# A transformer layer on eight cores: the first loads in another order, with V's weights in four pieces

**Profile.** How to read it: one execution, slowest core, us unless ns; L and a number is a source line. 1 busy time by engine, 2 the same in 40 slices (tenths; PEclk the granted TensorE clock), 3 DMA queues, 4 the chain that set the end, 5 groups by cost and what they waited for, 6 DMA issues and landing times.

```text
span 2296.7 us, 29891 instructions; the slowest of 8 cores (2288.5 to 2296.7 us)
## 1 busy us (share of the span) xinstructions
PE 2106.5 (92%) x9688; PEld 858.7 (37%) x9688; DVE 807.8 (35%) x1339; ACT 781.8 (34%) x1274; POOL 449.4 (20%) x605
## 2 busy tenths in 40 slices
PE   0998998898877888789999999999999999999999
PEld 0443222222222222234444444444444444444444
DVE  3643456555556544414322222222222222222222
ACT  1333886777999999401000000000000000000000
POOL 0000111341431444321111111111111111111111
PEclk9999999999999999999999999999999999999999
DMA  7433111110200000044444444445544444444446
GB/s 170 156 92 92 19 19 19 19 20 18 92 1 1 1 1 1 19 156 144 150 156 149 153 154 149 156 154 186 193 149 154 156 148 155 152 151 156 150 153 193
DMA packets 70803, 250.27 MB, mean 109 GB/s; under 512 B 8192, under 2 KB 8448, under 8 KB 68480
## 3 DMA queue, kind: packets, MB, share of 16 engines
q0 software_dynamic: 58608, 214.59, 29.9%
q1 hardware_dynamic: 12048, 33.76, 4.2%
HBM read 152.51 MB, written 8.39 MB: 70 GB/s over the span
## 4 chain that ended last, share of the span: by engine, by line
PE 77%; DVE 8%; ACT 6%; issue 5%; DMA 2%; POOL 1%; DVEq 0%; ACTq 0%; SPq 0%; POOLq 0%
PE pf L289 63%; PE pav L318 5%; ACT et L640 5%; PE ps L307 4%; PE ps L247 2%; DMA ring<-x 2%; PE ps L237 2%; DVE rm L448 1%; DVE qm L444 1%; DVE den L493 1%; DVE den L497 1%; DVE bias_s L415 1%; DVE num L495 1%; DVE q L436 1%; DVE bst L376 1%
## 5 line engine op out<-in xcount | busy, mean ns | idle before, releaser
L289 PE MATMUL pf<-q,ring 128*128 128x512 bf16 x4096 | 887.6, 379 | 21.7 <-DMA ring<-wf 21.0
L640 ACT ACTIVATE et<-ps,bias_s 128x512 bf16<-128x512 f32 x1024 | 620.2, 737 | 91.3 <-PE ps L309 87.8
L289 PEld LDWEIGHTS pf<-q,ring 128*128 128x128 bf16 x4096 | 401.0, 98 | 507.1 <-issue 25.6
L656 ACT ACTIVATE et<-pf,sg_s 128x512 f32<-128x512 f32 x128 | 87.9, 687 | 1196.5 <-PE pf L289 1196.5
L289 PE MATMUL pf<-fused,ring 128*128 128x512 bf16 x2048 | 443.3, 379 | 0.0
L677 POOL DMA_DIRECT2D ring<-wf x384 | 203.0, 529 | 1108.2 <-PE pf L289 1090.6
L318 PE MATMUL pav<-et,v_tm 128*128 128x512 bf16 x1024 | 312.0, 395 | 29.1 <-DVE den L497 16.5
L289 PEld LDWEIGHTS pf<-fused,ring 128*128 128x128 bf16 x2048 | 200.4, 98 | 241.6
L307 PE MATMUL ps<-q,k_fm 64*128 64x512 bf16 x512 | 203.4, 397 | 63.7 <-ACT et L640 63.2
L470 DVE SCALAR_TENSOR_TENSOR sqb<-et,pf 128x512 bf16<-128x512 f32 x128 | 88.0, 688 | 463.1 <-ACT et L656 463.1
L309 PE MATMUL ps<-q,k_fm 64*128 64x512 bf16 x512 | 206.2, 403 | 0.0
(11 more groups left out here) (93 smaller groups left out, 1029.0 us busy)
## 6 DMA issues: line engine op xcount, KB each, us to landing
ring<-wf POOLq DMA_DIRECT2D x384, 512.0 KB, 3.4
ring<-x SPq DMA_DIRECT2D x11, 1024.0 KB, 5.4
ring<-wqt POOLq DMA_DIRECT2D x16, 512.0 KB, 5.3
q<-x SPq DMA_DIRECT2D x5, 1024.0 KB, 4.8
x1a<-xt SPq DMA_DIRECT2D x1, 4096.0 KB, 20.3
x1b<-xt SPq DMA_DIRECT2D x1, 4096.0 KB, 18.1
yt<-x1a SPq DMA_DIRECT2D x16, 256.0 KB, 4.3
yt<-x1b SPq DMA_DIRECT2D x16, 256.0 KB, 4.2
```

The source lines that it names most:

```text
L289: ins = t.matmul(bank, w, rhs, start=(c == 0), stop=(c == n - 1))
L640: a.activation(et[:, (2 * n + s) % 10, :], sbank[2 * (n % 2) + s][:], AF.Exp, bias=bias_s[:, 2 * P + s:2 * P + s + 1], scale=0.125).then_i ...
L656: a.activation(th, fbank[GI[key] % 2][:], AF.Tanh, scale=sg_s[:, 16 * qt + it:16 * qt + it + 1]).then_inc(S["th"], 1)
```

**Timings so far.**

| | before |
|---|---|
| median of 3 runs | 2300.23 us (2297.6 to 2583.6) |
| profiled execution: time, span | 2298.22 us, 2296.7 us |
| spans of the 8 cores | 2288.5 to 2296.7 us |
| mean granted TensorE clock | 0.978 to 0.982 |
| busy: TensorE, VectorE, ScalarE, GpSimd | 92%, 35%, 34%, 20% |
| first transpose on TensorE | at 49.24 us |
| first V projection on TensorE | at 55.50 us |

**Task.**

```python
q, k, v = ln(x) @ Wq.T, ln(x) @ Wk.T, ln(x) @ Wv.T      # 2048, 512 and 512 wide
a_dot = softmax(q k^T / 8) v                            # by head, over 2048 keys
sigma_q = elu(q)                                        # in 4 groups of 512
a_mem = (sigma_q @ memory) / (sigma_q @ memory_norm)
w = sigmoid(memory_weight)
x = x + a_dot * (1 - w) + a_mem * w
h = ln(x)
x = x + ((silu((h @ Wg) * s_gate) * ((h @ Wu) * s_up)) @ Wd) * s_down
```

**Patch.** SyncE's queue now begins with two constants (the memory weight and the identity matrix) and x tiles 0, 1 and 2; the other five constants follow ahead of tile 3. V's weights are loaded in four pieces with a semaphore each, and the first V projection waits for them one by one. K's weights, the memory and its norm are issued when the last piece of V has landed. The waits for constants and memory move to where each is first used, and VectorE's scaling of the constants moves behind the projections.

```diff
...
 
             def project_v(i):
                 gi = KVI["v", i]
-                if i == 0:
-                    t.wait_ge(S["wv"], 16)
                 t.wait_ge(S["trev"], 2 * i + 2)
                 if gi >= 4:
                     t.wait_ge(S["kvfree"], gi - 3)
                 for c in range(16):
+                    if i == 0 and c % 4 == 0:
+                        t.wait_ge(S["wv%d" % (c // 4)], 16)
                     ins = t.matmul(sbank[gi % 4][:], lnq[i // 4][:, c, (i % 4) * 128:(i % 4 + 1) * 128],
                                    wv[:, c, :], start=(c == 0), stop=(c == 15))
                 ins.then_inc(S["kv"], 1)
...
                             t.wait_ge(S["fuse"], 64 * key[1] + 16 * key[2] + c + 1)
                         rhs = fused[:, c, :]
                 elif kind == "kn":
+                    if key[1] == 0:
+                        t.wait_ge(S["const"], 16 * 5)
                     t.wait_ge(S["ksq"], key[1] + 1)
                     w, rhs = blk[:], sigma[:, key[1] % 4, :]
                 elif kind == "qn":
...
                     w, rhs = blk[:], sqb[:, key[2], :]
                 elif kind == "md":
                     if c == 0:
+                        t.wait_ge(S["memw"], 32)
                         t.wait_ge(S["sigma"], 4 * MI[key[1:3]] + 4)
                     w, rhs = mnorm[:, c, :], sigma[:, c, :]
                 elif kind == "mf":
...
                     t.matmul(avb[s][:], v_tm[:, kt, P % 4, 64 * s:64 * s + 128], et[:, (2 * n + s) % 10, :],
                              start=(kt == 0), stop=(kt == 15)).then_inc(S["av"], 1)
 
-            t.wait_ge(S["const"], 16 * 7)
-            t.wait_ge(S["memw"], 32)
+            t.wait_ge(S["eye"], 16)
             transposes(0)
             for i in range(16):
                 if i < 15:
...
 
             v.memset(epsc[:], EPS)
             v.memset(v_tm[:, :, :, 64:128], 1.0).then_inc(S["vinit"], 1)
-            v.wait_ge(S["wcol"], 1)
-            v.tensor_scalar(out=wcol[:, 1:2], in0=wcol[:, 0:1], scalar1=-1.0, scalar2=1.0,
-                            op0=ALU.mult, op1=ALU.add).then_inc(S["csu"], 1)
-
-            v.tensor_scalar(out=sg_s[:], in0=sg_s[:], scalar1=0.5, scalar2=None,
-                            op0=ALU.mult).then_inc(S["csu"], 1)
-            v.wait_ge(S["csu"], 2)
-            v.tensor_tensor(su_s[:], su_s[:], sg_s[:], ALU.mult).then_inc(S["csu"], 1)
 
             def st(i, c):
                 return stat[:, i % 2, c:c + 1]
...
                 v.wait_ge(S["dve"], n)
                 v.tensor_tensor(qs[b][:, c, :], tm[:, c % 2, :], nmean, ALU.add).then_inc(S["ln2"], 1)
 
-            v.wait_ge(S["const"], 16 * 7)
             moments(0)
             for i in range(16):
                 if i < 15:
...
                 evacuate(key)
                 if key in (("kn", 10), ("kn", 11)):
                     k_square(key[1] + 4)
+            v.wait_ge(S["wcol"], 1)
+            v.tensor_scalar(out=wcol[:, 1:2], in0=wcol[:, 0:1], scalar1=-1.0, scalar2=1.0,
+                            op0=ALU.mult, op1=ALU.add).then_inc(S["csu"], 1)
+
+            v.wait_ge(S["const"], 16 * 5)
+            v.tensor_scalar(out=sg_s[:], in0=sg_s[:], scalar1=0.5, scalar2=None,
+                            op0=ALU.mult).then_inc(S["csu"], 1)
+            v.wait_ge(S["csu"], 2)
+            v.tensor_tensor(su_s[:], su_s[:], sg_s[:], ALU.mult).then_inc(S["csu"], 1)
+            v.wait_ge(S["csu"], 3)
             for P in range(32):
                 elu = ELU_AT.get(P)
                 for k in range(16):
...
                     ln2_chunk(1, at - V_LN - 1)
 
         def run_act(a):
-            a.wait_ge(S["const"], 16 * 7)
+            a.wait_ge(S["mw"], 16)
             a.activation(wcol[:, 0:1], mw_s[:], AF.Sigmoid).then_inc(S["wcol"], 1)
 
             def root(i):
...
                     g.wait_ge(S["pool"], n_own[0])
                     g.tensor_tensor(acc[:, 1, :], acc[:, 1, :], pt[:], ALU.add).then_inc(S["stat"], 1)
 
-            g.dma_start(out=wv[:].rearrange("p c f -> p (c f)"), in_=wvt_d[:], single_packet=True
-                        ).then_inc(S["wv"], 16)
+            for c in range(4):
+                g.dma_start(out=wv[:, 4 * c:4 * c + 4, :].rearrange("p c f -> p (c f)"),
+                            in_=wvt_d[:, c * 2048:(c + 1) * 2048], single_packet=True).then_inc(S["wv%d" % c], 16)
+
+            g.wait_ge(S["wv3"], 16)
             for kc in range(4):
                 g.dma_start(out=wk[:, kc, :], in_=wkt_d[kc], single_packet=True).then_inc(S["wk"], 16)
             g.dma_start(out=mem_s[:].rearrange("p c f -> p (c f)"), in_=mem_d[:]).then_inc(S["memw"], 16)
...
                     moments((1, 3))
 
         def run_sync(y):
-            for dst, src in ((eyeb, eyeb_d), (blk, blk_d), (ones, ones_d), (sg_s, sg_d), (su_s, su_d),
-                             (sd_s, sd_d), (mw_s, mw_d)):
-                y.dma_start(out=dst[:], in_=src[:]).then_inc(S["const"], 16)
+            y.dma_start(out=mw_s[:], in_=mw_d[:]).then_inc(S["mw"], 16)
+            y.dma_start(out=eyeb[:], in_=eyeb_d[:]).then_inc(S["eye"], 16)
             for i in range(16):
+                if i == 3:
+                    for dst, src in ((blk, blk_d), (ones, ones_d), (sg_s, sg_d), (su_s, su_d), (sd_s, sd_d)):
+                        y.dma_start(out=dst[:], in_=src[:]).then_inc(S["const"], 16)
                 if i >= 3:
                     y.wait_ge(S["apply"], i - 2)
                 y.dma_start(out=xstage[i % 3], in_=x_d[i * 128:(i + 1) * 128, :]).then_inc(S["xs%d" % (i % 3)], 16)
...
```

More of the change, by code:

```diff
@@ L25 @@
 SEM_NAMES = (
-    "const", "wv", "wk", "memw", "xs0", "xs1", "xs2", "x1a", "x1b", "out",
+    "eye", "mw", "const", "wv0", "wv1", "wv2", "wv3", "wk", "memw", "xs0", "xs1", "xs2", "x1a", "x1b", "out",
     "ring0", "ring1", "ring2", "ring3",
```

**Outcome.** New time over old: 0.9957, so close to no change.

The kernel takes 2290.39 us as the median of all its runs, against 2299.86 us before. Disturbed runs, in which one die runs at a lower clock, are left out of all that follows: the others take 2289.0 us in the mean of four, against 2299.0 us, and the ratio is 0.9957, with a 95% interval of 0.9939 to 0.9974. That is 10.0 us gained (0.43%), and inside 2%.

The account below looks back on a forecast made before the run. The prediction took the kernel, where the change acts, to be bound by its first loads, not arithmetic. About 15 us gained by K's first projection should all reach the end: 2300 - 15 = 2285 us, within 2278 to 2293 us.

Parts of the forecast that it names:

- The start: Up to K's first projection: x tile 1 lands near 18 us, not 44.4 us; K starts near 60.5 us, not 75.3 us.
- take turns by whole loads: At the first loads: each hardware-queue load goes only after one whole software-queue load; constants need 19 to 30 us.
- The sum: Before tile 5: six x tiles (24 us) and about three quarters of the weights, so it lands near 50 us.
- The step that failed: After K's first projection: the rest takes as long as before, so the gain of about 15 us reaches the end.
- The strongest other way: At K's first projection: K's held-back weights come near 80 us, TensorE waits 5 us longer, time 2305 us.

**Why the prediction was right in the time and too high in the gain.**

**The start: right in size, wrong in the unit.** The prediction held that x tile 1, which lands behind the constants and nearly all weights, bounds the start; that with the change tile 5 would land near 50 us and V's fourth projection and K's first one would start near 56 and 60.5 us; and that this is worth about 15 us there. Measured on the slowest cores were 49.62 us, 55.95 us and 59.40 us, and the gain at K's first projection is 14.8 us in the mean of the cores. That is the main cause of the faster kernel: the first K projection starts at 59.0 us instead of 73.8 us, because x tiles 0 to 5 come while the weights come, and no longer after most of them. Tile 5, which the forecast goes by, was nearly but not quite what ended the last wait: VectorE had finished tile 4 at 54.21 us, and TensorE was busy with V's third projection until 55.06 us, which took 5.53 us instead of the 3.45 us of the fourth, at a granted clock of 0.63 (1.00 in the fourth).

But it let the queues take turns by whole loads, and they take turns by packets: 164 packets of the weights against 163 of the constants between 8 and 20 us of the kernel before. It read the turns from constants that landed after 19 to 30 us; two of the seven landed after 1.8 and 3.0 us, before V's weights, and that it did not weigh. The sum came out right all the same, because an x tile and a quarter of V's weights have 128 packets each, so that turns by load and turns by packet give the same order.

What the sum did not contain is the five constants left ahead of x tile 3. Each has 128 short rows, and so costs as many turns as V's whole 2 MB in 16 KB packets. With the change they pass between V's weights and K's, when GpSimd's queue is empty (495 small packets within 4 us), so leaving them out did no harm. That they cost nothing hangs on two parts of the change. With K's weights issued at once instead of after V's last piece, or with V's weights as one load, they met weight packets, and tile 3 came at 49 and 51 us instead of 33 us. K's first projection then started at 69.0 and 70.2 us, and the time was 0.9996 and 1.0 of the time before: the 3.6 to 4.8 us still gained there did not reach the end. With the constants moved behind tile 5 and nothing else, these two kernels reach 0.9971 and 0.9973; with all constants ahead of x again and the rest of the change kept, 0.9975. So the change works as a whole: x first, V in 4 KB packets, and a pause between V and K in which the small packets pass alone.

**The step that failed** is the last: "what follows is as long as before, so all of it should reach the end". Of 14.8 us at K's first projection, 14.2 us reach the attention, 12.3 us its end, 11.7 us the end of the mean core, 10.5 us the slowest core's, and 10.0 us the timed runs. The largest loss is in the attention, which takes 734.7 us instead of 732.8 us in the mean. Of its 32 pairs of heads, number 11 (counted from 0) grew from 24.6 us on all cores to at least 25.6 us: a VectorE multiplication now runs beside a GpSimd addition and takes 1.39 us instead of 0.43 us, and on four of the cores a stretch at the lower clock falls into the same pair, which then takes 27.2 us. The addition comes 0.35 us earlier because a pause of VectorE in the pair before is gone, in every kernel with the new order; that this pause is the loading of VectorE's instructions, moved by the one instruction that the change adds, is a reading of the rows and was not tested. Delaying TensorE's first transposes by 6 us left the mean of the attention within 1 us (735.6 us), and no run took the collision away. The smaller losses, 0.6 us ahead of the attention and 0.6 us behind it, were not followed to a cause.

The slowest core is one of those with the lowest mean granted clock, 0.975; cores at 0.980 and above end at 2278.9 to 2280.2 us, two at 0.975 at 2285.9 and 2286.2 us. That the clock sets which core is last is read from these rows; it was not tested.

**The strongest other way**, K's weights arriving near 80 us, did not come: K's projection directly follows V's fourth, at 59.40 us. Its kind of failure was real all the same. With K's weights issued at once it was x tile 3, not K's weights, that came too late, and the gain was gone.

**What to carry to other kernels.**

Count the packets of small loads, not their bytes: beside the packets of another queue a constant with one short row for each partition costs as many turns as a large load with as many packets. Put such loads where the other queue is empty, or behind what the first work needs, and give the weights beside an urgent load small packets (here 4 KB beside rows of 8 KB). Then follow the gain stage by stage through all cores: 14.8 us at the start were 10.0 us at the end, and a change at the start can move two engines against each other in the attention, at 480 us.

**What the runs showed of the hardware.**

- Two DMA queues with work shared the engines one packet each, a packet being one row of a load: 164 to 163, 256 to 258 and 607 to 606 packets, while the shares of time were 95.6% to 3.4%, 52.9% to 48.0% and 92.4% to 8.4%.
- A bf16 multiplication on VectorE with its operands in SBUF took 1.39 us instead of 0.43 us when a GpSimd addition had begun 0.16 us before it. When it began first, the addition took 1.34 us instead of 1.26 us. The Trainium skill, "SBUF — State Buffer", section "Who interferes with whom", says that a VectorE instruction with two SBUF inputs contends with a GpSimd one that reads SBUF, and that the one issued first decides who waits; the trace agrees with these numbers.
- VectorE started the same cast 0.40 us after its wait had ended on all eight cores of the kernel before, and 0.04 us after it in every kernel with the new order, where it has one instruction more ahead of the cast.
- Cores that run the same program on the same work ended 7.3 us apart (2278.9 to 2286.2 us) within one execution, in the order of their granted clock but for the smallest differences.
